# New orders of the stages on the five engines in a first attention layer and two local-attention layers

## The edit

Other orders in the lists of both layers.

Each list keeps the same stages and gets another order and other shifts; the functions of the stages, the tables `FILL_A` and `FILL_B`, and the last part of the kernel stay. The ring's banks follow TensorE's new lists. Of layer A the lists of SyncE and ScalarE are shown, of layer B those of TensorE, VectorE and GpSimd. In layer A's SyncE list the shift 46 of `consts` puts the loads of the constants and weights before all else, and the x tiles (`load`) behind them; `setup_a` of TensorE and VectorE (shift 6) and `setup_f` of ScalarE (shift 3) also come ahead of everything else there.

```diff
--- before.py
+++ after.py
@@ -208,28 +208,26 @@
 ORDER_A = {
-    "sp": [("load", 0, 0), ("vshift", 0, -2), ("load_r", 0, -3), ("vshift", 1, -2), ("moments_y", 0, -5),
-           ("load", 1, 0), ("finish", 0, -5), ("vmove", 0, -2), ("consts", 0, 0), ("vmove", 1, -2)],
...
-    "act": [("setup_f", 0, 0), ("gelu", 0, -2), ("turn_p2", 1, -1), ("gelu", 1, -2), ("rope", 0, 0),
-            ("gelu", 2, -2), ("turn_h", 1, 0), ("gelu", 3, -2), ("rope", 1, 0), ("turn_o", 0, -1),
-            ("turn_o", 1, -1), ("turn_qk", 0, 0), ("scores", 0, 0), ("turn_h", 0, 1), ("turn_qk", 1, 0),
-            ("scores2", 0, 0), ("turn_p2", 0, 0), ("turn_f", 0, -1), ("scores2", 1, 0), ("scores", 1, 0)],
...
+    "sp": [("load_r", 0, -1), ("vmove", 0, 0), ("consts", 0, 46), ("vmove", 1, 0), ("finish", 0, -3),
+           ("moments_y", 0, -2), ("load", 0, 2), ("vshift", 1, 0), ("load", 1, 2), ("vshift", 0, 1)],
...
+    "act": [("rope", 0, 0), ("turn_p2", 1, -1), ("gelu", 1, -2), ("turn_h", 1, 0), ("gelu", 2, -2), ("gelu", 3, -2),
+            ("turn_qk", 0, 0), ("rope", 1, 0), ("turn_o", 0, -1), ("scores", 0, 0), ("turn_o", 1, -1),
+            ("turn_qk", 1, 0), ("scores2", 0, 0), ("turn_p2", 0, 0), ("scores", 1, 0), ("turn_h", 0, 1),
+            ("turn_f", 0, -1), ("scores2", 1, 0), ("setup_f", 0, 3), ("gelu", 0, -1)],
...
 }
@@ -1033,42 +1031,37 @@
 ORDER_B = {
...
-    "pe": [("project_q", 0, 0), ("down", 1, -4), ("turn_p2", 0, -1), ("turn_p", 1, -1), ("project_k", 1, 0),
-           ("up", 2, -3), ("values", 0, -1), ("turn_p2", 1, -1), ("up", 3, -3), ("project_v", 1, 0),
-           ("values", 1, -1), ("project_q", 1, 0), ("project_v", 0, 0), ("up", 4, -3), ("bias", 0, 0),
-           ("turn_qk", 0, 0), ("turn_h", 0, 1), ("up", 5, -3), ("turn_h", 1, 1), ("turn_f", 0, -2),
-           ("scores", 0, 0), ("scores2", 0, 0), ("out", 1, -1), ("out", 0, -1), ("turn_qk", 1, 0), ("up", 0, -2),
-           ("up", 1, -2), ("scores", 1, 0), ("scores2", 1, 0), ("project_k", 0, 1), ("turn_p", 0, 0),
-           ("down", 0, -3)],
-    "dve": [("up", 2, -2), ("mid", 1, -2), ("moments", 0, -1), ("spin_k", 1, 1), ("up", 3, -2), ("turn_o", 0, 0),
-            ("swap_f", 4, -2), ("swap_f", 5, -2), ("turn_o", 1, 0), ("sums_q", 1, 1), ("split", 4, 1),
-            ("spin_q", 1, 1), ("norm", 0, -1), ("mid", 2, -2), ("mid", 3, -2), ("up", 4, -2), ("up", 5, -2),
-            ("turn_f", 0, -1), ("turn_h", 0, 2), ("bias", 0, 1), ("turn_h", 1, 2), ("scores", 0, 1),
-            ("mid", 4, -2), ("mid", 5, -2), ("scores2", 0, 1), ("swap_f", 1, -1), ("swap_f", 2, -1), ("out", 0, 0),
-            ("swap_f", 3, -1), ("invert", 0, 1), ("split", 3, 4), ("out", 1, 0), ("scores", 1, 1), ("up", 0, -1),
-            ("up", 1, -1), ("swap_f", 0, 0), ("invert2", 0, 1), ("scores2", 1, 1), ("turn_p", 0, 1),
-            ("invert", 1, 1), ("down", 0, -2), ("sums_k", 0, 2), ("spin_k", 0, 2), ("mid", 0, -1),
-            ("sums_q", 0, 2), ("spin_q", 0, 2), ("down", 1, -2), ("invert2", 1, 1), ("turn_p", 1, 1),
-            ("sums_k", 1, 2)],
...
-    "pool": [("swap", 1, 11), ("load_r", 0, 7), ("scale2", 0, 10), ("scale", 1, 10), ("scale2", 1, 10),
-             ("swap", 2, 11), ("project_k", 0, 11), ("project_q", 0, 11), ("moments", 0, 9), ("swap", 0, 12),
-             ("project_k", 1, 11), ("rope", 0, 12), ("swap", 3, 10), ("project_q", 1, 11), ("scale", 0, 11),
-             ("swap", 4, 8)],
...
+    "pe": [("project_q", 0, 0), ("up", 2, -3), ("turn_p", 1, -1), ("project_k", 1, 0), ("up", 3, -3),
+           ("turn_p2", 1, -1), ("values", 0, -1), ("values", 1, -1), ("project_v", 0, 0), ("turn_h", 0, 1),
+           ("project_q", 1, 0), ("bias", 0, 0), ("project_v", 1, 0), ("turn_qk", 0, 0), ("up", 4, -3), ("up", 5, -3),
+           ("turn_f", 0, -2), ("scores", 0, 0), ("scores2", 0, 0), ("out", 0, -1), ("out", 1, -1), ("up", 0, -2),
+           ("turn_qk", 1, 0), ("up", 1, -2), ("down", 0, -3), ("turn_h", 1, 1), ("scores", 1, 0), ("scores2", 1, 0),
+           ("project_k", 0, 1), ("down", 1, -3), ("turn_p", 0, 0), ("turn_p2", 0, 0)],
+    "dve": [("out", 0, 1), ("mid", 5, -1), ("out", 1, 1), ("up", 0, 0), ("swap_f", 3, 0), ("invert", 0, 2),
+            ("split", 4, 1), ("down", 0, -1), ("invert2", 0, 2), ("up", 1, 0), ("turn_h", 1, 3), ("scores", 1, 2),
+            ("scores2", 1, 2), ("invert", 1, 2), ("down", 1, -1), ("sums_k", 0, 3), ("spin_k", 0, 3), ("invert2", 1, 2),
+            ("turn_p", 0, 2), ("mid", 0, 0), ("sums_q", 0, 3), ("spin_q", 0, 3), ("mid", 1, 0), ("up", 2, 0),
+            ("turn_p", 1, 2), ("sums_k", 1, 3), ("moments", 0, 1), ("spin_k", 1, 3), ("up", 3, 0), ("swap_f", 4, 0),
+            ("swap_f", 5, 0), ("mid", 2, 0), ("turn_o", 0, 2), ("norm", 0, 1), ("swap_f", 0, 1), ("turn_o", 1, 2),
+            ("bias", 0, 3), ("sums_q", 1, 3), ("turn_h", 0, 4), ("spin_q", 1, 3), ("mid", 3, 0), ("up", 4, 0),
+            ("up", 5, 0), ("turn_f", 0, 1), ("scores", 0, 3), ("scores2", 0, 3), ("swap_f", 1, 1), ("split", 3, 4),
+            ("mid", 4, 0), ("swap_f", 2, 1)],
...
+    "pool": [("load_r", 0, -4), ("swap", 1, 0), ("scale", 0, -1), ("scale2", 0, -1), ("rope", 0, 0), ("swap", 2, 0),
+             ("scale", 1, -1), ("scale2", 1, -1), ("project_k", 0, 0), ("moments", 0, -2), ("project_q", 0, 0),
+             ("swap", 0, 1), ("swap", 3, -1), ("project_k", 1, 0), ("project_q", 1, 0), ("swap", 4, -3)],
 }
```

More of the change, by code:

```diff
@@ L226 @@
-    "act": [("setup_f", 0, 0), ("gelu", 0, -2), ("turn_p2", 1, -1), ("gelu", 1, -2), ("rope", 0, 0),
-            ("gelu", 2, -2), ("turn_h", 1, 0), ("gelu", 3, -2), ("rope", 1, 0), ("turn_o", 0, -1),
-            ("turn_o", 1, -1), ("turn_qk", 0, 0), ("scores", 0, 0), ("turn_h", 0, 1), ("turn_qk", 1, 0),
-            ("scores2", 0, 0), ("turn_p2", 0, 0), ("turn_f", 0, -1), ("scores2", 1, 0), ("scores", 1, 0)],
-    "pool": [("kmove", 1, -2), ("with_bias", 0, -1), ("moments_f", 0, -2), ("moments", 1, 0), ("rope", 1, -1),
-             ("kmove", 0, -1), ("with_bias", 1, -1), ("rope", 0, 0), ("moments_y", 0, -3), ("norm_f", 0, -2),
-             ("moments", 0, 1)],
+    "sp": [("load_r", 0, -1), ("vmove", 0, 0), ("consts", 0, 46), ("vmove", 1, 0), ("finish", 0, -3),
+           ("moments_y", 0, -2), ("load", 0, 2), ("vshift", 1, 0), ("load", 1, 2), ("vshift", 0, 1)],
@@ new lines @@
+    "dve": [("moments_f", 0, -1), ("scores", 1, 0), ("norm_f", 0, -1), ("scores2", 1, 0), ("setup_a", 0, 6),
+            ("setup_f", 0, 0), ("down", 1, -2), ("turn_h", 0, 1), ("values", 0, 0), ("turn_f", 0, -1), ("norm", 1, 1),
+            ("moments_y", 0, -2), ("values2", 0, 0), ("turn_p", 1, 0), ("gelu", 0, -1), ("rope", 0, 1), ("gelu", 1, -1),
+            ("gelu", 2, -1), ("values", 1, 0), ("turn_h", 1, 1), ("gelu", 3, -1), ("values2", 1, 0), ("moments", 0, 2),
+            ("finish", 0, -2), ("moments", 1, 2), ("rope", 1, 1), ("scores", 0, 1), ("scores2", 0, 1), ("out", 0, 0),
+            ("down", 0, -1), ("turn_p", 0, 1), ("out", 1, 0), ("norm", 0, 2)],
@@ new lines @@
+    "pe": [("turn_h", 1, 0), ("turn_p2", 1, -1), ("setup_a", 0, 6), ("up", 2, -2), ("up", 3, -2), ("values", 1, -1),
+           ("values2", 1, -1), ("turn_qk", 0, 0), ("project", 1, 0), ("scores", 0, 0), ("turn_o", 0, -1),
+           ("down", 0, -2), ("turn_o", 1, -1), ("turn_qk", 1, 0), ("out", 0, -1), ("turn_p", 0, 0), ("out", 1, -1),
+           ("scores", 1, 0), ("setup_f", 0, 0), ("down", 1, -2), ("turn_p2", 0, 0), ("values", 0, 0), ("turn_h", 0, 1),
+           ("turn_f", 0, -1), ("values2", 0, 0), ("turn_p", 1, 0), ("project", 0, 1), ("up", 0, -1), ("up", 1, -1)],
@@ new lines @@
+    "act": [("rope", 0, 0), ("turn_p2", 1, -1), ("gelu", 1, -2), ("turn_h", 1, 0), ("gelu", 2, -2), ("gelu", 3, -2),
+            ("turn_qk", 0, 0), ("rope", 1, 0), ("turn_o", 0, -1), ("scores", 0, 0), ("turn_o", 1, -1),
+            ("turn_qk", 1, 0), ("scores2", 0, 0), ("turn_p2", 0, 0), ("scores", 1, 0), ("turn_h", 0, 1),
+            ("turn_f", 0, -1), ("scores2", 1, 0), ("setup_f", 0, 3), ("gelu", 0, -1)],
+    "pool": [("moments", 0, 0), ("kmove", 0, -1), ("with_bias", 0, -1), ("moments", 1, 0), ("moments_f", 0, -2),
+             ("with_bias", 1, -1), ("rope", 0, 0), ("kmove", 1, -1), ("moments_y", 0, -3), ("rope", 1, 0),
+             ("norm_f", 0, -2)],
@@ L1035 @@
 ORDER_B = {
[L1036 to L1044, removed]
@@ L1062 @@
[L1062 to L1067, removed]
@@ L1068 @@
-    "pool": [("swap", 1, 11), ("load_r", 0, 7), ("scale2", 0, 10), ("scale", 1, 10), ("scale2", 1, 10),
-             ("swap", 2, 11), ("project_k", 0, 11), ("project_q", 0, 11), ("moments", 0, 9), ("swap", 0, 12),
-             ("project_k", 1, 11), ("rope", 0, 12), ("swap", 3, 10), ("project_q", 1, 11), ("scale", 0, 11),
-             ("swap", 4, 8)],
+    "act": [("swap_f", 3, 0), ("turn_qk", 0, 2), ("up", 4, -1), ("project_v", 1, 2), ("up", 5, -1), ("turn_f", 0, 0),
+            ("swap", 1, 3), ("scores", 0, 2), ("mid", 4, -1), ("scores2", 0, 2), ("up", 0, 0), ("mid", 5, -1),
```

(11 more changed lines are left out.)

## The computation

```python
# layer A: 16 heads of 16, 4 key/value heads, window 64, rope, then gelu feed-forward 256 -> 1024 -> 256
h = layernorm(x, g1, b1)
q, k, v = h @ Wq + bq, h @ Wk + bk, h @ Wv + bv
attn = softmax(where(valid, rope(q) @ rope(k).T / 4, -1e9))
x = x + (attn @ v) @ Wo + bo
x = x + gelu(layernorm(x, g2, b2) @ Wf1 + bf1) @ Wf2 + bf2

# layer B, twice: 8 heads of 64, windows of 128 with the window before, xpos rotation
qkv = shift_token(x) @ wqkv
q, k = rotary_xpos(l2norm(q) * q_scale, l2norm(k) * k_scale)
x = x + local_attention(q, k, v) @ wo
h = layernorm(shift_token(x)) * ln_g + ln_b
a, g = split(h @ w1 + b1)          # 256 -> 2 x 682
x = x + (a * gelu(g)) @ w2 + b2    # 682 -> 256
```

## Baseline

| quantity | value |
|---|---|
| measured time, median of 3 runs | 1185.67 us (1179.91 to 1209.93) |
| span of the profiled execution, slowest core (core 7) | 1186.5 us |
| spans of the 8 cores | 1165.5 to 1186.5 us |
| PE (matmul) busy over the span | 1049.9 us, 88% |
| DVE, ACT, POOL busy over the span | 66%, 59%, 48% |
| PE busy in each 100 us from 400 to 1000 us | 84.07, 90.78, 90.38, 88.41, 89.84, 93.13 us |
| DVE busy in the same stretches | 71.03, 73.18, 71.64, 77.31, 72.15, 68.96 us |
| granted TensorE clock: 0 to 100, 100 to 200, 400 to 500, 900 to 1000 us | 0.86, 0.86, 0.98, 0.98 |
| SyncE queue: first x tiles issued at / constants and weights of layer A from | 2.15 us / 3.09 us to 11.65 us |

### Its profile

The page is one execution under the profiler, slowest core; times in us unless marked ns, Lnnn a source line. Parts: engine busy times, 40 slices in busy tenths (PEclk is TensorE's granted clock), DMA queues, the critical chain, the costliest instruction groups (busy, mean ns, idle before and its releaser), DMA issues. The chain is left out here.

```text
span 1186.5 us, 27455 instructions; the slowest of 8 cores (1165.5 to 1186.5 us)
## 1 busy us (share of the span) xinstructions
PE 1049.9 (88%) x9756; PEld 950.3 (80%) x9756; DVE 788.5 (66%) x2632; ACT 697.6 (59%) x1761; POOL 574.0 (48%) x559
## 2 busy tenths in 40 slices
PE   4989899999988878988998898899889989787997
PEld 3888898889987766877887787788778889766886
DVE  2667556766535668767766777877776774458765
ACT  2456556656533666766776776777656774346640
POOL 2112311332126676576558866666675571156532
PEclk9789978999887999999999998999999999979999
DMA  6002312121014222212233232232212223143200
GB/s 142 13 21 61 83 39 73 34 71 31 28 42 110 55 72 64 77 46 67 73 90 91 72 95 79 79 103 86 66 53 68 72 61 111 37 150 105 62 10 18
DMA packets 92425, 80.41 MB, mean 68 GB/s; under 512 B 12290, under 2 KB 85124, under 8 KB 91524
## 3 DMA queue, kind: packets, MB, share of 16 engines
q1 hardware_dynamic: 82404, 72.17, 21.3%
q10 hardware_dynamic: 9504, 5.44, 1.7%
q0 software_dynamic: 384, 1.05, 0.3%
HBM read 52.66 MB, written 14.42 MB: 57 GB/s over the span
## 5 line engine op out<-in xcount | busy, mean ns | idle before, releaser
L1388 POOL TENSOR_TENSOR b_sb_probs<-b_sb_probs,b_sb_r_sum 128x384 f32<-128x384 f32 x128 | 103.2, 827 | 191.3 <-DVE b_sb_r_sum L1668 191.3
L1495 ACT ACTIVATE b_sb_probs<-b_sb_probs,b_sb_neg_top 128x192 f32<-128x192 f32 x256 | 113.2, 446 | 2.8 <-DVE b_sb_neg_top L1637 2.4
L1637 DVE CUSTOM_DVE_ANT_0 b_sb_probs<-psum,b_sb_mask 128x192 f32<-128x192 f32 x256 | 75.4, 352 | 55.5 <-PE psum L1858 55.0
L61 PE MATMUL psum<-b_sb_fT_lo,b_sb_w_hi 128*128 128x256 f32 x352 | 102.6, 292 | 0.0
L62 PE MATMUL psum<-b_sb_fT_hi,b_sb_w_lo 128*128 128x256 f32 x352 | 98.7, 280 | 0.0
L63 PE MATMUL psum<-b_sb_fT_hi,b_sb_w_hi 128*128 128x256 f32 x352 | 98.5, 280 | 0.0
L572 ACT ACTIVATE a_probs<-a_probs,a_neg_top 128x128 f32<-128x128 f32 x256 | 77.3, 391 | 31.8 <-DVE a_neg_top L715 31.8
L478 POOL TENSOR_TENSOR a_qk_rows<-a_q_cos,a_q_sin 128x320 f32<-128x320 f32 x16 | 14.0, 874 | 162.4 <-DVEq L707 162.4
L61 PE MATMUL psum<-b_sb_w_lo,b_sb_hT_hi 128*128 128x512 f32 x192 | 80.9, 421 | 1.4 <-DVE b_sb_hT_lo L1596 0.7
L1858 PE MATMUL psum<-b_sb_kT,b_sb_qT 64*64 64x192 f32 x1024 | 58.0, 371 | 21.2 <-DVE b_sb_mid L1721 18.4
L63 PE MATMUL psum<-b_sb_w_hi,b_sb_hT_hi 128*128 128x512 f32 x192 | 76.0, 396 | 0.0
(11 more groups left out here) (319 smaller groups left out, 3826.2 us busy)
## 6 DMA issues: line engine op xcount, KB each, us to landing
Y<-b_sb_y SPq DMA_DIRECT2D x64, 128.0 KB, 2.0
b_sb_kT<-b_sb_kT SPq DMA_DIRECT2D x31, 256.0 KB, 2.9
b_sb_rope_in<-b_rope SPq DMA_DIRECT2D x16, 256.0 KB, 3.1
b_sb_v_far<-b_sb_v_own SPq DMA_DIRECT2D x64, 64.0 KB, 2.5
b_sb_res<-Y SPq DMA_DIRECT2D x32, 128.0 KB, 2.3
b_sb_x_f<-Y SPq DMA_DIRECT2D x64, 64.0 KB, 2.6
b_sb_res_f<-Y SPq DMA_DIRECT2D x32, 128.0 KB, 2.8
b_sb_h_in<-Y ACTq DMA_DIRECT2D x60, 64.0 KB, 2.1
```

The costliest lines, as they stand in the source:

```text
L61: pe.matmul(out, w_hi, x_lo, start=first, stop=False)
L1388: pool.tensor_tensor(p, p, r, ALU.mult)\
L1495: ins = act.activation(probs[b][:, n // 2, :, n % 2, :], probs[b][:, n // 2, :, n % 2, :], ACT.Exp, bias=neg_top[b][:, n:n + 1], scale=-1. ...
L1637: return dve.tensor_tensor_reduce(out=probs[b][:, m, :, j, :], in0=ring.out(t, (f"s{m}", b), 512)[:, j * B_SPAN:(j + 1) * B_SPAN].rearrang ...
```

## On the chip

New time over old: 0.9325, so faster.

The changed kernel took 1108.02 us (median of 4 runs, 1103.95 to 1109.03) against 1186.28 us before; the ratio is 0.9325, with a 95% interval of 0.929 to 0.9359, so it is 78 us faster. The profiled execution has a span of 1102.2 us on the slowest core (core 3); the eight cores took 1081.1 to 1102.2 us.

The account below looks back on a forecast made before the run. The prediction took TensorE, busy 88% of the span, to bound the kernel, so only its waits could be won: 1185.7 - 28 (layer B) - 4 (layer A) + 5 (start) = 1159 us, range 1132 to 1190 us.

Parts of the forecast that it names:

- The step that read the wait of values (17.0 us) as one for `up`'s bank: Layer B: second bank of values of tile 1 reuses `up` 2's shortly after; the new list puts four stages between.
- The step that let half of the 56.7 us of waits go: Layer B: of four TensorE waits totalling 56.7 us, about half, some 28 us, goes, since new waits replace part.
- The sum: Whole kernel: 1185.7 us less 28 in layer B, less 4 in layer A, plus 5 at the start, is 1159 us.
- The term of layer A: Layer A: of 9.8 us of TensorE waits at stake, 4 us won.
- The reading of `norm`: Layer B, VectorE's list: `norm` ahead of `spin_q`, so `turn_f` should find its tile ready; its wait was 11.1 us.
- that place of `moments` as a danger to `project_q`: Layer B, GpSimd's list: `moments` ahead queues `project_q` behind TensorE's late stages; part of the 1234 us case; slower by over 2%: 0.10.
- The term of the start: Start: x tiles queue behind the weights, and ScalarE's weight setup (4.1 us) precedes the first turned tile; 5 us lost.

## Afterwards

### Why the prediction was wrong

The prediction had the direction, but 1159 us instead of 1108.02 us, below the range of 1132 to 1190 us. It added three terms: 28 us won in layer B, 4 us in layer A, 5 us lost at the start. Measured between the two profiled executions (medians of the eight cores), they are 64, 21 and 3 us.

**The main cause.** The ring gives each use the bank that was used eight uses earlier in TensorE's list. In layer B of the kernel before, `values` of tile 1 (the products of the probabilities with v) so takes a PSUM bank that the k projection of tile 1 had used, and VectorE empties that bank late, in `spin_k`, behind `moments`. TensorE waited for VectorE there, and then VectorE, which walks a fixed list, waited at `turn_o` for what `values` had been late to make. With nothing but this bank exchanged for another, and all lists as before, layer B went from 680.3 to 642.4 us, 38 of its 64 us. With `values` put back on that bank in the changed kernel it went from 616.5 to 640.6 us. The use that `values` changed places with was the turned keys in the one and the v projection in the other, so what the two have in common is this bank. In the new TensorE list `values` of tile 1 stands right behind `values` of tile 0, and eight uses back lie two banks of `turn_p`, which are empty by then.

The kernel before, in order of time (start, length in us; at the end the idle time of the engine and what the profile says ended it):

```profile
590.54 0.74 DVE L1619 TENSOR_TENSOR b_sb_qk_sin<-psum,b_sb_rope 128x256 f32<-128x256 f32 x2
...
591.21 0.47 DVE L1721 SCALAR_TENSOR_TENSOR b_sb_mid<-psum,b_sb_b,b_sb_gate 128x256 f32<-128x256 f32 x1
...
591.60 0.74 DVE L1680 TENSOR_TENSOR b_sb_oT_lo<-psum,b_sb_oT_hi 128x256 fp32r<-128x256 f32 x2
...
592.05 0.33 PE L1913 MATMUL psum<-b_sb_pT,b_sb_v_far 64*64 64x128 f32 x2 [1.47 <-DVE b_sb_mid L1721]
...
593.71 0.66 ACT L1517 ACTIVATE b_sb_oT_hi<-psum 128x256 fp32r<-128x256 f32 x2 [1.80 <-PE psum L1913]
...
594.12 0.42 DVE L1680 TENSOR_TENSOR b_sb_oT_lo<-psum,b_sb_oT_hi 128x256 fp32r<-128x256 f32 x1 [1.79 <-ACT b_sb_oT_hi L1517]
```

`spin_k` ends at 591.28 us, `values` starts at 592.05 us after 1.47 us of idle time, and VectorE, at `turn_o` of tile 1, stands idle for 1.79 us until ScalarE has split its output. The same place in the changed kernel:

```profile
542.34 0.33 PE L1906 MATMUL psum<-b_sb_pT,b_sb_v_far 64*64 64x128 f32 x2
...
542.78 0.75 DVE L1612 TENSOR_TENSOR b_sb_qk_sin<-psum,b_sb_rope 128x256 f32<-128x256 f32 x2
```

`values` starts 1.2 us before `spin_k` ends, and waits for nothing. In 11 steps it started 0.68 to 0.77 us behind the end of `spin_k` before the change, and in 13 steps 1.0 to 2.3 us ahead of it after.

**The step that read the wait of values (17.0 us) as one for `up`'s bank failed.** TensorE's row of waits at `values` named `up`'s multiply on VectorE. The trace lists twelve waits on eight semaphores ahead of `values`, and one of these is of the bank of `turn_p` of tile 1, which `up` 3 uses next and VectorE had just emptied, so the row took the latest update for the cause. The first bank that `values` takes was `spin_k`'s, eight uses back in TensorE's list; the second is that of `up` 2, as the prediction said, but VectorE's list has that multiply ahead of `spin_k`. With the first bank exchanged and `up`'s left alone, the wait was gone. The distances before the change could not tell the two apart: `up` 3 ended 0.39 us behind `spin_k` in every one of the 11 steps, so `values` started 0.29 to 0.38 us behind `up` just as regularly. With the bank put back into the changed kernel, `values` once started 1.13 us before `up` had ended, and still 0.57 us behind `spin_k`. Nor did the new list give `up` 2 more room, as the prediction had it: four stages lie between it and `values` in both lists.

**The step that let half of the 56.7 us of waits go, since new waits would replace the other half, failed.** In the new lists TensorE's idle time in layer B fell from 73.0 to 27.6 us, by 45 us, and the largest row of waits left has 5.6 us. A wait that closes a loop between two engines cost more than its own row here: the bank alone, with 17.0 us in its row, gave 38 us. The wait of scores for `up` (18.4 us) went with it, to 0.4 us, as VectorE had come to `up` later by what it waited at `turn_o`. That wait, first in the kernel before, then with nothing but the bank exchanged (380 to 1000 us):

```profile
DVE b_sb_oT_lo L1680 <- ACT b_sb_oT_hi L1517: 23.1, 17, 1.8
```

```profile
DVE b_sb_oT_lo L1690 <- ACT b_sb_oT_hi L1527: 8.4, 14, 2.7
```

The instructions of `norm`, which stand between `turn_o` and that `up` in VectorE's list, became shorter as well (last section), so how much of the wait of scores is due to `turn_o` alone is not shown.

**The sum had no term for TensorE's clock.** Layer B's busy time fell from 607.7 to 588.9 us with the same matmuls. The granted clock in layer B is at one of two levels, 1.2 or 2.4 GHz (but for at most 4 us, on two cores, before the change), and its mean rose from 0.955 to 0.980. By an estimate from these means, 0.045 x 680.3 = 31 us of layer B were lost to the lower level before and 0.020 x 616.5 = 12 us after; the difference is about the 19 us by which the busy time fell. TensorE stood idle 11% of layer B before (73.0 of 680.3 us) and 4% after. Between 400 and 900 us the clock of the slowest core fell to the lower level seven times before the change, each time behind a wait of `turn_f` of 0.9 to 1.0 us and within 1 us of the end of one of scores of 1.5 to 3.7 us; after it, it did not fall there once. With the bank alone exchanged the mean clock was 0.973 and the busy time 598.1 us, without any change to the work of TensorE. Fewer waits thus paid twice here.

**The term of layer A was mis-sized.** 4 us were forecast, from two waits of 9.8 us; layer A's idle time fell from 24.0 to 6.8 us, and its length from 317.2 to 296.3 us. With layer A's lists alone it was 300.3 us. The two waits were not all that was there to win: TensorE's waits in the kernel before, from 40 to 300 us, have four more rows with 7.7 us together, and a wait of 5.0 us ends at 27.7 us. Two of these rows, and that wait:

```profile
PE psum L969 <- DVE a_mid_lo L790: 2.9, 5, 0.6
PE psum L898 <- POOL a_qk_rows L478: 2.9, 1, 2.9
```

```profile
27.73 0.66 PE L886 MATMUL psum<-a_b_rows,a_e 128*128 128x384 f32 x1 [4.99 <-DVE a_hT_lo L688]
```

After the change these waits come to 0.8 us in all from 40 to 280 us, and that wait is gone. Which entries of layer A's lists did that was not tried.

**The reading of `norm` was half right.** It was said that `norm` ahead of `spin_q` would end the wait of `turn_f` (14.6 us over the whole of layer B). Moved alone, it did (3.3 us left) and won 20 us in layer B. But with the bank exchanged as well, layer B took 659.9 us instead of 642.4 us, because VectorE then stood 44.9 us at `norm` for GpSimd's `moments`, and scores waited 24.0 us for `up` again. With `moments` moved too, ahead of `project_q`, layer B took 634.3 us. The prediction had named that place of `moments` as a danger to `project_q`; the three edits together show that it belongs to the gain.

**The term of the start was about right, for one of its two reasons.** The x tiles lie behind the weights, and the first product comes at 25.4 instead of 22.5 us: 3 us lost, 5 forecast. On the slowest cores VectorE's first statistic of x began at 21.4 instead of 15.6 us. ScalarE's setup of the weights (4.1 us), the other reason, fell into the time in which it would have waited for that tile: it ended at 25.02 us, 0.3 us after TensorE had turned the tile. Before the change it stood between the first tile and the second, and the wait of 5.0 us at 27.7 us was for that second tile.

**What stays open.** The three small edits give 46 of layer B's 64 us. Of the other 18 us, 7 lie in the pace (32.5 against 32.05 us in each of 15 steps) and 11 in filling and emptying the pipeline (layer B less 15 steps: 146.3 us against 135.8 us); which entries give them was not isolated.

### What to carry to other kernels

In a ring of banks that is given out in the order of one engine's list, look up for each use which use lies one round back, who empties it and where that stands in the emptying engine's list; a row that names the releaser of a wait for many semaphores is a hint. That the start follows the end of one instruction by the same time in every step is no proof either, when a second instruction always ends the same time behind the first, as here (0.39 us); exchanging the one bank is the test. Two engines with fixed lists that waited for each other once a step cost more here than the idle time in the row (38 us for 17.0), and the gain in idle time also came back as clock on TensorE. An entry that was moved ahead of its producer's place in another engine's list brought a new wait of 44.9 us: move the pair.

### What the runs showed of the hardware

VectorE's `norm`, on operands in SBUF, took anything from 0.4 to 1.4 us an instruction in the kernel before, and nearly always 0.4 us with the bank exchanged. The line by tile (min/median/max ns), first before, then with the exchanged bank:

```profile
L1706 DVE TENSOR_SCALAR b_sb_xn<-b_sb_x_f,b_sb_mv,b_sb_rstd x32: 399/728/1371, 441.1 to 1010.9; 128x256 f32<-128x256 f32 x32
```

```profile
L1716 DVE TENSOR_SCALAR b_sb_xn<-b_sb_x_f,b_sb_mv,b_sb_rstd x32: 397/403/1350, 430.5 to 965.6; 128x256 f32<-128x256 f32 x32
```

In the kernel before all 24 long ones (0.7 us and more) run beside a GpSimd instruction over 128x512 that was under way when they began, and end 0.15 us after it ends:

```profile
598.28 1.05 POOL L1368 TENSOR_TENSOR b_sb_qk_cos<-b_sb_qk_cos,b_sb_r_norm 128x512 f32<-128x512 f32 x1
598.75 2.01 DVE L1706 TENSOR_SCALAR b_sb_xn<-b_sb_x_f,b_sb_mv,b_sb_rstd 128x256 f32<-128x256 f32 x2
599.28 1.32 POOL L1344 TENSOR_TENSOR b_sb_rope<-b_sb_rope_in,b_sb_qk_scale 128x512 f32<-128x512 f32 x1
```

The two instructions of `norm` took 2.01 us here, where 0.8 us would do, and ended at 600.76 us, just after GpSimd's at 600.60 us. With the bank exchanged, 28 of the 32 run beside GpSimd too, but beside its powers over 128x8 (some 1.65 us each), and all 28 took 0.4 us. The Trainium skill, page "SBUF — State Buffer", section "Who interferes with whom", says that a `tensor_scalar` of VectorE in a two-port mode and a GpSimd instruction share a pair of ports, and that the second one to come is held until the first has finished. By that rule, the trace agrees beside the instructions over 128x512 (2.01 us beside two of them), though no row shows in which mode `norm` ran; beside the powers it does not, for there `norm` began while one was under way and was not held. How much of the gain comes from this was not measured by itself; the time of `norm` in layer B fell from 27.6 us to 15.6 us with the change, on the two slowest cores.

A start after a wait also took longer where more waits stand ahead of it: scores, with five in its code (the trace lists three), started 0.15 us behind the release in all 11 steps, and values, with twelve, 0.68 to 0.77 us, or 0.57 to 0.75 us with the bank put back into the changed kernel. That this time grows with the count is only read from these two.
